# The last unit's weight tiles: two output tiles and one tile of A split ahead instead of two and three

## The chip, the cores and the metric

The kernel runs on the 8 cores of one Trainium2 chip, each core with a program of its own and no exchange between them. The metric is the time of one execution in microseconds (us), that of the slowest core. Each core has TensorE (matmul; its weight load is listed apart), VectorE (DVE), ScalarE (ACT), GpSimd (POOL) and SyncE (SP), which here only issues transfers.

## The reference

Two layers over x of shape 2 x 512 x 1024, each a cross attention and a feed-forward step:

```python
x = x + _L0_xattn_ref(_layernorm(x), ctx_4096, wq, wk, wv, wo, ln_w)
x = x + _L0_ffn_ref(_layernorm(x), W_base, b_base, W_router, A, B)
x = x + _L1_xattn_ref(_layernorm(x), ctx_4096, Wq, Wk, Wv, Wo)      # 32 heads of 128, 4 KV heads
x = x + _L1_ffn_ref(_layernorm(x), A_w, B_w, Wq_w, keys)            # 64 experts of rank 8, top 16
```

The change lies where the third line ends and the fourth begins. The last step is, for each row of x,

```python
scores = (x @ Wq_w.T) @ keys.T
top_vals, top_idx = jax.lax.top_k(scores, 16); gate = softmax over the 16, 0 elsewhere
z = (x @ A_w.T) * gate repeated 8 times
out = z @ B_w.T * 2
```

## The kernel before

**Precision.** Every product is made of three: each operand is split into a high part (fp32r, made by ScalarE with `hi`, L1390) and a low part (the rest, `operand - high`, made by VectorE with `lo`, L1797, or by GpSimd with its own `lo`, L1665). TensorE adds high x high (L893), high x low (L894) and low x high (L895) in `mm3`.

**The second attention.** Each core owns 128 rows of x. The 32 heads are done in 8 units (`NU`) of four heads, and each unit goes over 12 key blocks (`C1`). So there are 96 places, "slots", numbered `unit * 12 + block`; the last unit has slots 84 to 95. In a key block TensorE transposes the exponentials of the four heads (L1023), ScalarE and VectorE make high and low part (`ph`, `pl`), and two blocks later TensorE multiplies them with the values into one bank. Between the blocks lie the query tiles of a later unit and the output tiles (`wo`) of the unit before. The output of unit 6 is made in blocks 8, 9 and 11 of unit 7; the second half of its bank waits for an addition by VectorE (L2038).

**After the last block.** VectorE scales the last unit's result by the inverse sums (L2071, two halves of 256 columns; the inverses go through DRAM, L853 and L858). ScalarE makes the high parts (`ah<-act 128x256`), VectorE the low parts (`al<-act,ah 128x256`), TensorE the output of the last unit with `wo` tiles 0 to 3 (L1317, L1322, then 24 matmuls of 256 columns). VectorE adds it to x (L2084), takes mean and variance (L2088), subtracts the mean (L2092) and puts variance plus epsilon in `ve` (L2093). GpSimd makes `rstd` of it by a power (L1675). TensorE transposes the row (L1342), ScalarE and VectorE make its parts (`xh<-ps`, `xl<-ps`), and then follow router (L1349), the product with A (4 tiles), the gate, the product with B (4 tiles) and the final additions (L2124).

**The weight tiles.** A tile is 128 x 1024 fp32 (512 KB). It is loaded by SyncE into one of four raw places (`RAW`: `graw` 0 and 1, `x`, `graw_more`), and split into a high and a low part in one of 14 part places (`PART`), where TensorE reads them. For n, the tile's number from the start of the second attention, n = 60 to 63 are the last unit's output tiles, n = 64 to 67 the A tiles (`in_aw_dram`) and n = 68 to 71 the B tiles (`in_bw_dram`).

**What sets the order.** Each engine has one queue and works in program order. `SPLIT_AT[w]` is the slot in which ScalarE and GpSimd split tile w; `LATE_AT1` gives it by hand for the late tiles, and a tile with 96 or more is split behind the last unit: on ScalarE after the two high parts of the last output, but ahead of the high parts of the transposed row. `LOAD_AT[w]` is the slot in whose place SyncE issues the load; it follows from the split of the tile that had the same raw place before, and SyncE waits there until GpSimd has made that tile's low part:

```python
def load_g(w, src, cols=D):
    if before(RAW, w) is not None:
        wait(*split_done(before(RAW, w)))
```

A B tile has the raw place of the A tile with the same index (tile 71 that of tile 67). SyncE's own instructions keep their order under the change, only the slots of some loads differ.

Of the kernel before, what the change touches and what calls it, by code (L numbers as in the profile page):

```python
# [92 lines left out]
G_Z = G_L1 + len(TILES1)  # L93
G_BW = G_Z + 4
# [3 lines left out]


LATE_PART = {62: 10, 63: 9, 64: 11, 65: 12, 66: 13, 67: 5, 68: 2, 69: 0, 70: 1, 71: 3}  # L100
LATE_AT1 = {52: 67, 53: 68, 54: 70, 55: 72, 60: 84, 61: 85, 62: 88, 63: 90, 64: 92, 65: 94, 66: 95}


def raw_slot(w):
# [21 lines left out]
def before(ring, w):  # L126

    return max((v for v in range(w) if ring[v] == ring[w]), default=None)
# [21 lines left out]
for _n in range(NPRE, NG - G_L1):  # L150
# [4 lines left out]
    _free = 0 if _last is None else TILES1[TILE1_W.index(_last)][3] + 1  # L155
    _at = LATE_AT1.get(_n, NSLOTS if _n >= 60 else _use - (EARLY_LEAD if _early else LEAD))
    SPLIT_AT[_w] = max(_free, _at, SPLIT_AT.get(_w - 1, 0))
    LOAD_AT[_w] = max(SPLIT_AT.get(before(RAW, _w), -1) + 1, LOAD_AT.get(_w - 1, 0))
    assert _n not in LATE_AT1 or SPLIT_AT[_w] == LATE_AT1[_n]

# [34 lines left out]
def block_program(nc, x_in, ctxT, w_kv0, w_kv1, wq0, wo0, lnw, wbase, bbase, a0, b0, wr0,  # L195
                  wq1, wo1, aw, bw, wr1, keysT, out):
    ctx = ExitStack()
    with ctx:
# [403 lines left out]
        def _(sp):  # L602
# [279 lines left out]
            for k, (_, cols) in enumerate(FFN_OUT):  # L882

                wait(bw_added, k + 1)
                sp.dma_start(out[:, cols], x[:, 0, cols]).then_inc(out_stored, 16)
# [770 lines left out]
        def _(po):  # L1656
# [10 lines left out]
            def g_split(w):  # L1667
                po.wait_ge(g_hi, G(w))
                n = cols_of(w)
                lo(low_of(w)[:, 0:n // P, :], tiled(raw_of(w)[:, 0:n]), high_of(w)[:, 0:n // P, :]).then_inc(g_lo, 1)  # L1670


            def inv_root(i):
                po.wait_ge(ln_dve, (i + 1))
                po.tensor_tensor(rstd[:, :], ve[:, :], neghalf[:, :], ALU.pow).then_inc(ln_pool, 1)  # L1675
# [83 lines left out]
            for w in range(G_L1 + NPRE, NG):  # L1759
                if SPLIT_AT[w] >= NSLOTS:  # L1760
                    g_split(w)
                if w == G_BW:
                    inv_root(3)

        @block.vector
# [409 lines left out]
```

## Time and profile before

| | us |
|---|---|
| Median of 3 timed runs (lowest, highest) | 888.58 (887.51, 890.06) |
| Profiled execution, its own time | 889.69 |
| Its span on the slowest core, core 1 | 887.8 |
| Spans of cores 0 and 2 to 7 | 885.8, 885.0, 884.3, 884.5, 882.5, 882.2, 887.1 |
| TensorE busy on core 1 | 859.2 (97%) |
| VectorE, ScalarE, GpSimd busy on core 1 | 453.2, 439.6, 484.0 |

The profiled execution is one of its own beside the three. The spans of the cores differ by 5.6 us. TensorE is busy by its records nearly all the time up to 850 us; the last 40 us are a chain across engines.

### The profile page before, as it was taken

Reading aid. Unit: us, or ns where it says so; the run is one execution under the profiler, and the core shown is the slowest. Engines: PE = TensorE matmul, PEld = TensorE weight load, DVE = VectorE, ACT = ScalarE, POOL = GpSimd, SP = SyncE. Lnnn points to the kernel's source line nnn. Section 1 sums busy time; section 2 is a strip of 40 time slices with the busy share of each in tenths; the row PEclk is TensorE's granted clock in tenths of the full one; section 3 lists DMA queues with packets and bytes.
Section 4 is the critical chain, followed back from the end, with each engine's and each line's share of the span. In section 5 each row is a group of like instructions: output and inputs, shape, how many; then the busy total and the mean of one; then the engine's idle time right before and its main releaser. Section 6 shows DMA issues by size and latency. Waiting matters only on the chain.

```text
span 887.8 us, 11807 instructions; the slowest of 8 cores (882.2 to 887.8 us)
## 1 busy us (share of the span) xinstructions
PE 859.2 (97%) x4382; PEld 646.2 (73%) x4382; DVE 453.2 (51%) x703; ACT 439.6 (50%) x714; POOL 484.0 (55%) x236
## 2 busy tenths in 40 slices
PE   6999999999999999999999999999999999999977
PEld 6888865555655437888788888887788888887756
DVE  2645886777777433760503322145555555555563
ACT  3251266666656683412321133467577577575740
POOL 4634456766867632525444224865376685671862
PEclk9999999999999999999999999999999999999998
DMA  8666231112221024522421134575475766663550
GB/s 205 200 178 164 54 79 55 46 28 66 68 62 22 3 66 151 158 94 68 140 98 60 48 113 160 190 213 140 116 153 145 169 142 157 156 154 60 119 178 24
DMA packets 71978, 99.94 MB, mean 113 GB/s; under 512 B 19904, under 2 KB 35520, under 8 KB 71904
## 3 DMA queue, kind: packets, MB, share of 16 engines
q1 hardware_dynamic: 71920, 99.18, 42.7%
q8 instruction: 35, 0.57, 0.3%
q14 instruction: 23, 0.19, 0.1%
HBM read 85.24 MB, written 7.62 MB: 105 GB/s over the span
## 4 chain that ended last, share of the span: by engine, by line
PE 83%; DMA 4%; SPq 3%; POOL 3%; ACT 3%; issue 2%; DVE 2%; ACTq 0%; DVEq 0%; POOLq 0%
PE ps L893 18%; PE ps L895 17%; PE ps L894 17%; PE ps L1034 7%; PE ps L999 7%; PE ps L1055 6%; PE ps L1023 4%; PE ps L1073 3%; SPq L694 2%; ACT e L1584 1%; DMA x<-in_x_in_dram 1%; PE ps L957 1%; POOL esum L1710 1%; DMA x<-in_aw_dram 1%; POOL gl L1665 1%
## 5 line engine op out<-in xcount | busy, mean ns | idle before, releaser
L1665 POOL TENSOR_TENSOR gl<-graw,gh 128x1024 fp32r<-128x1024 f32 (+1 forms) x69 | 139.4, 2023 | 217.0 <-ACT gh L1390 217.0
L1876 DVE TENSOR_REDUCE half<-ps 128x1 f32<-128x512 f32 x256 | 161.1, 683 | 56.6 <-PE ps L999 56.0
L1390 ACT ACTIVATE gh<-graw 128x1024 fp32r<-128x1024 f32 (+1 forms) x69 | 62.8, 911 | 187.8 <-PE ps L895 176.8
L1483 ACT ACTIVATE ex<-ps 128x512 f32<-128x512 f32 x176 | 92.3, 609 | 50.3 <-PE ps L1034 49.3
L999 PE MATMUL ps<-kp,qp 96*128 96x512 f32 x256 | 109.5, 428 | 0.1
L1034 PE MATMUL ps<-qp,kp 98*128 98x512 f32 x256 | 102.8, 420 | 1.0 <-ACT ex L1483 0.6
L1797 DVE TENSOR_TENSOR pl<-ps,ph 128x512 fp32r<-128x512 f32 x96 | 65.3, 685 | 71.2 <-ACT ph L1390 70.9
L1390 ACT ACTIVATE ph<-ps 128x512 fp32r<-128x512 f32 x96 | 56.6, 597 | 73.6 <-PE ps L1023 73.5
L999 PEld LDWEIGHTS ps<-kp,qp 96*128 96x128 f32 x256 | 79.2, 309 | 17.9 <-DVE half L1876 5.9
L2012 DVE TENSOR_REDUCE nmax<-ps 128x1 f32<-128x1536 f32 x32 | 56.2, 1758 | 48.8 <-PE ps L895 48.8
L1034 PEld LDWEIGHTS ps<-qp,kp 98*128 98x128 f32 x256 | 48.7, 193 | 42.6 <-issue 21.0
L1023 PE MATMUL ps<-ident,e 128*128 128x128 f32 x384 | 56.8, 272 | 0.0
L1710 POOL TENSOR_TENSOR esum<-ex 128x1024 f32<-128x1024 f32 x20 | 47.0, 2384 | 17.2 <-PE ps L1073 16.7
L1023 PEld LDWEIGHTS ps<-ident,e 128*128 128x128 f32 x384 | 47.4, 140 | 12.3 <-issue 0.4
L1797 DVE TENSOR_TENSOR al<-act,ah 128x512 fp32r<-128x512 f32 (+1 forms) x18 | 28.8, 1608 | 52.8 <-ACT ah L1390 52.8
L1665 POOL TENSOR_TENSOR xl<-graw,xh 128x1024 fp32r<-128x1024 f32 x15 | 35.9, 2398 | 33.3 <-ACT xh L1390 33.3
L1584 ACT ACTIVATE e<-ps,nmax 128x1536 f32<-128x1536 f32 x32 | 49.2, 1539 | 4.2 <-DVE nmax L2012 4.2
L1710 POOL TENSOR_TENSOR esum<-more,ex 128x1024 f32<-128x1024 f32 x15 | 35.3, 2381 | 21.4 <-PE ps L1073 21.4
L893 PE MATMUL ps<-gh,xh 128*128 128x512 f32 x116 | 46.1, 397 | 0.0
L893 PE MATMUL ps<-ch,gh 128*128 128x512 f32 x96 | 38.3, 399 | 7.9 <-DVE cl L1779 6.7
L895 PE MATMUL ps<-gh,xl 128*128 128x512 f32 x116 | 45.3, 390 | 0.0
L894 PE MATMUL ps<-gl,xh 128*128 128x512 f32 x116 | 45.2, 389 | 0.0
(306 smaller groups left out, 2061.3 us busy)
## 6 DMA issues: line engine op xcount, KB each, us to landing
graw<-in_wo_dram SPq DMA_DIRECT2D x24, 512.0 KB, 5.2
graw<-in_wq_dram SPq DMA_DIRECT2D x22, 512.0 KB, 5.2
craw<-in_ctxT_dram SPq DMA_DIRECT2D x15, 512.0 KB, 4.7
graw<-in_w_kv_dram SPq DMA_DIRECT2D x24, 256.0 KB, 2.8
x<-in_wq_dram SPq DMA_DIRECT2D x9, 512.0 KB, 4.2
graw_more<-in_wq_dram SPq DMA_DIRECT2D x9, 512.0 KB, 5.2
qp<-qh SPq DMA_DIRECT2D x64, 64.0 KB, 2.0
graw<-in_wbase_dram SPq DMA_DIRECT2D x8, 512.0 KB, 3.6
```

What stands on the lines that cost most here:

```text
L893: pe.matmul(o, wh, mh, start=start, stop=False, skip_group_check=not check)
L894: pe.matmul(o, wh, ml, start=False, stop=False, skip_group_check=not check)
L895: return pe.matmul(o, wl, mh, start=False, stop=stop, skip_group_check=not check)
L999: pe.matmul(ps[:, item_bank(g, k), :], qp[0:NK0, g % 3, j, :].rearrange("p (n t) -> p t n", t=TT)[:, t, :], kp[0:NK0, g % 3, half * 512:(h ...
L1023: tr = pe.transpose(ps[:, bank, t * P:(t + 1) * P], e[:, t, c * P:(c + 1) * P], ident[:, :])
L1034: pe.matmul(ps[:, st_bank(n), :], kp[0:NK0 + 2, g % 3, c * P:(c + 1) * P], qp[0:NK0 + 2, g % 3, j, :], start=True, stop=True).then_inc(st_ ...
L1390: return sc.activation(o, i, ACT.Copy, scale=scale)
L1483: sc.activation(room0(g, j, u)[:, i * T:(i + 1) * T], ps[:, st_bank(c), :], ACT.Exp).then_inc(exp0_done, 1)
L1665: return po.tensor_tensor(o, i, h.bitcast(F32), ALU.subtract)
L1710: po.tensor_tensor(esum[:, j, :], room0(g, j, 2 * p), room0(g, j, 2 * p + 1), ALU.add).then_inc(pair_added, 1)
L1797: return v.tensor_tensor(o, i, h.bitcast(F32), ALU.subtract)
L1876: v.tensor_reduce(half0[:, g % 2, j, t, half:half + 1], ps[:, item_bank(g, k), :], X, ALU.max).then_inc(mx0_done, 1)
```

## The change

Tiles 62 and 63 (the last unit's output tiles 2 and 3) are split in slots 89 and 91 instead of 88 and 90, tile 64 (the first A tile) in slot 95 instead of 92, and tiles 65 and 66 (the second and third A tile) behind the last unit instead of in slots 94 and 95. GpSimd's power for the last normalisation, which stood behind the split of the first B tile (68), stands behind that of the third A tile (66).

```diff
-LATE_AT1 = {52: 67, 53: 68, 54: 70, 55: 72, 60: 84, 61: 85, 62: 88, 63: 90, 64: 92, 65: 94, 66: 95}
+LATE_AT1 = {52: 67, 53: 68, 54: 70, 55: 72, 60: 84, 61: 85, 62: 89, 63: 91, 64: 95}
...
             for w in range(G_L1 + NPRE, NG):
                 if SPLIT_AT[w] >= NSLOTS:
                     g_split(w)
-                if w == G_BW:
+                if w == G_Z + 2:
                     inv_root(3)
```

The loads whose slot moves with it are those of tiles 66 and 67 (slots 90 and 92 instead of 89 and 91), 68 (96 instead of 93), 69 (97 instead of 95) and 70 (97 instead of 96).

On ScalarE, from block 2 of the last unit on, the rows stood like this before. `ph` is the high part of a key block, `ah<-act 128x512` that of unit 6's output, `q1h` and `k1h` those of output tiles 2 and 3, `late` those of the first three A tiles, `ah<-act 128x256` those of the last unit's output, `xh<-graw_more` that of the fourth A tile:

```order
 L1390 ACTIVATE ph<-ps 128x512 x3
 L1390 ACTIVATE ah<-act 128x512
 L1390 ACTIVATE q1h<-x 128x1024
 L1390 ACTIVATE ph<-ps 128x512 x2
 L1390 ACTIVATE k1h<-graw_more 128x1024
 L1390 ACTIVATE ph<-ps 128x512 x2
 L1390 ACTIVATE late<-graw 128x1024
 L1390 ACTIVATE ph<-ps 128x512 x2
 L1390 ACTIVATE late<-graw 128x1024
 L1390 ACTIVATE ph<-ps 128x512
 L1390 ACTIVATE late<-x 128x1024
 L1390 ACTIVATE ah<-act 128x256 x2
```

The same place of ScalarE now:

```order
 L1390 ACTIVATE ph<-ps 128x512 x3
 L1390 ACTIVATE ah<-act 128x512
 L1390 ACTIVATE ph<-ps 128x512
 L1390 ACTIVATE q1h<-x 128x1024
 L1390 ACTIVATE ph<-ps 128x512 x2
 L1390 ACTIVATE k1h<-graw_more 128x1024
 L1390 ACTIVATE ph<-ps 128x512 x4
 L1390 ACTIVATE late<-graw 128x1024
 L1390 ACTIVATE ah<-act 128x256 x2
 L1390 ACTIVATE late<-graw 128x1024
 L1390 ACTIVATE late<-x 128x1024
```

All three `late` rows stand behind block 10, two of them behind the high parts of the last output. In both kernels the fourth A tile, the four B tiles and then the high parts of the transposed row follow.

On GpSimd, from the low parts of the three `late` tiles on, the difference is one row. `xl<-graw_more` is the low part of the fourth A tile, `gl_more` that of the first B tile, the last `gl` that of the third B tile:

```order
 L1665 TENSOR_TENSOR late<-graw,late 128x1024 x2
 L1665 TENSOR_TENSOR late<-x,late 128x1024
+L1675 TENSOR_TENSOR rstd<-ve,neghalf 128x4
 L1665 TENSOR_TENSOR xl<-graw_more,xh 128x8x128
 L1665 TENSOR_TENSOR gl_more<-graw,gh_more 128x1024
-L1675 TENSOR_TENSOR rstd<-ve,neghalf 128x4
 L1665 TENSOR_TENSOR gl<-graw,gh 128x1024
 L1665 TENSOR_TENSOR gl<-x,gh 128x1024
```

The power moved ahead of two low parts.

## Rows read from the trace of the kernel before

**Rows 1.** The page's head: span of the slowest core.

```profile
span 887.8 us, 11807 instructions; the slowest of 8 cores (882.2 to 887.8 us)
```

**Rows 2.** Chain that ended last, core 1: start us, us, what.

```profile
842.47 9.31 DMA x<-in_aw_dram
```

**Rows 3.** Timeline of ScalarE, core 1: start us, us, engine, line, operation, [idle before].

```profile
846.95 0.60 ACT L1390 ACTIVATE ph<-ps 128x512 fp32r<-128x512 f32 x1
851.81 1.06 ACT L1390 ACTIVATE late<-x 128x1024 fp32r<-128x1024 f32 x1 [4.26 <-DMA x<-in_aw_dram]
852.77 0.70 ACT L1390 ACTIVATE ah<-act 128x256 fp32r<-128x256 f32 x2
...
861.52 1.06 ACT L1390 ACTIVATE xh<-graw_more 128x1024 fp32r<-128x1024 f32 x1 [1.30 <-DMA graw_more<-in_bw_dram]
864.93 0.60 ACT L1390 ACTIVATE xh<-ps 128x512 fp32r<-128x512 f32 x1 [2.35 <-PE ps L1342]
```

**Rows 4.** Timeline of TensorE's matmuls, core 1.

```profile
845.84 0.60 PE L1023 MATMUL ps<-ident,e 128*128 128x128 f32 x4
847.00 0.50 PE L893 MATMUL ps<-gh,ah 128*128 128x512 f32 x1 [0.56 <-DVE x L2038]
...
851.68 0.39 PE L895 MATMUL ps<-gh,al 128*128 128x512 f32 x1
853.32 0.47 PE L1317 MATMUL ps<-xh,ah 128*128 128x512 f32 x1 [1.25 <-ACT ah L1390]
...
858.76 0.28 PE L893 MATMUL ps<-q1h,ah 128*128 128x256 f32 x1
...
861.50 0.28 PE L895 MATMUL ps<-k1h,al 128*128 128x256 f32 x1
863.78 1.97 PE L1342 MATMUL ps<-ident,act 128*128 128x128 f32 x8 [2.00 <-DVE act L2092]
```

**Rows 5.** Timeline of VectorE, core 1.

```profile
846.26 0.68 DVE L2038 TENSOR_TENSOR x<-ps,x 128x512 f32<-128x512 f32 x1
...
850.75 1.11 DVE L2071 TENSOR_TENSOR act<-ps,x 128x256 f32<-128x256 f32 x2 [2.48 <-PE ps L895]
853.20 4.93 DVE L1797 TENSOR_TENSOR al<-act,ah 128x256 fp32r<-128x256 f32 x2 [1.34 <-ACT ah L1390]
...
864.03 0.14 DVE L2093 TENSOR_SCALAR ve<-mv 128x1 f32<-128x1 f32 x1
...
885.06 0.48 DVE L2124 SCALAR_TENSOR_TENSOR x<-ps,t,x 128x256 f32<-128x256 f32 x1 [0.95 <-PE ps L1383]
```

**Rows 6.** Timeline of GpSimd, core 1.

```profile
852.94 2.37 POOL L1665 TENSOR_TENSOR late<-x,late 128x1024 fp32r<-128x1024 f32 x1 [2.98 <-ACT late L1390]
855.40 2.45 POOL L1665 TENSOR_TENSOR xl<-graw_more,xh 128x1024 fp32r<-128x1024 f32 x1
...
864.26 1.01 POOL L1675 TENSOR_TENSOR rstd<-ve,neghalf 128x4 f32<-128x4 f32 x1 [3.85 <-DVE ve L2093]
```

**Rows 7.** Timeline of SyncE's issues, core 1.

```profile
842.02 0.34 SPq L858 DMA_DIRECT2D x<-inv1s  x1
...
857.98 0.33 SPq L615 DMA_DIRECT2D graw_more<-in_bw_dram  x1
```

**Rows 8.** Transfers from 815 to 888 us, core 1: issues, KB each, median us to landing.

```profile
x<-inv1s SPq DMA_DIRECT2D x1, 256.0 KB, 7.8
```

**Rows 9.** TensorE of core 1 by windows: length, busy (matmuls), granted clock, DMA.

```profile
864.00:866.00 2.00, 1.74 (x8) 0.50 0.00 0
872.00:874.00 2.00, 2.00 (x6) 0.51 0.00 0
```

**Rows 10.** The same windows view of TensorE on core 4.

```profile
866.00:868.00 2.00, 1.70 (x19) 1.00 0.00 0
```

**Rows 11.** Timelines of ScalarE and VectorE on core 4, the tail's two ends.

```profile
864.93 1.08 ACT L1390 ACTIVATE xh<-ps 128x512 fp32r<-128x512 f32 x2 [1.99 <-PE ps L1342]
...
881.73 0.48 DVE L2124 SCALAR_TENSOR_TENSOR x<-ps,t,x 128x256 f32<-128x256 f32 x1 [0.95 <-PE ps L1383]
```

## The prediction

> **What bounds the kernel now.** The profiled execution took 889.69 us, with a span of 887.8 us on its slowest core, core 1 [rows 1]; the three timed runs have a median of 888.58 us, 1.1 us lower. I read the page first: TensorE is busy almost all the way, so only a stretch in which it stands still can give time back, or cost some. Then I read the chain of work that ended last. Over the last 60 us it leaves TensorE and goes through the load of a tail weight tile: the third tile of A, issued at 842.47, took 9.31 us to land [rows 2].
>
> Then I read the timelines of the engines one under the other. ScalarE works in program order. After the last key block's high part (846.95) it stands before the high part of that third A tile, waits 4.26 us for its load, starts it at 851.81 and only then makes the high parts of the last unit's output, at 852.77 [rows 3]. TensorE, which had issued its last matmul of the unit before at 851.68, could have gone on at 851.91 but starts the last output at 853.32 [rows 4]. VectorE's low parts of the same output then take 4.93 us for two small subtractions [rows 5]; over that time GpSimd is subtracting the third and the fourth A tile (852.94 and 855.40), and the two low parts come out as these two end [rows 6]. So the stretch from 852 to 859 is a stall of the output product, and its root is the early split.
>
> Behind it lies a second chain that this change touches: output, normalisation (the variance is ready at 864.03 + 0.14 = 864.17 [rows 5]), transposes, the high parts of the transposed row on ScalarE at 864.93 [rows 3], the router, the products with A, the gate, the products with B. ScalarE's queue has every remaining tile split ahead of those high parts; the last one starts at 861.52 [rows 3] and is over 2.4 us before it is missed. GpSimd takes the inverse root at 864.26, after 3.85 us of waiting [rows 6], when the low parts up to the first B tile are done.
>
> **The change part by part.** No work is added or removed; five high and low parts and one small power on GpSimd stand elsewhere.
>
> (a) Output tiles 2 and 3 one block later. Their low parts on GpSimd were held by GpSimd's queue or the load. ScalarE now makes the high part of block 5 before the first and that of block 7 before the second, instead of behind them.
>
> (b) The first A tile goes to the last block, so the high parts of blocks 8 to 10 come out as soon as they are transposed. In between VectorE has an addition on which TensorE waits: it runs at 846.26, after a low part that ScalarE held back [rows 5], and TensorE begins at 847.00 with 0.56 us idle; behind four transposes issued at 845.84 the next product could start some 0.36 us later, at 846.20 [rows 4]. With the blocks early, this addition is early too: gain 847.00 - 846.20 = 0.80 us. Nothing more is to be had in the blocks: TensorE is dense there.
>
> (c) The second and third A tile behind the output's high parts. TensorE's last matmul ahead of the output moves from 851.68 to 850.88, so the output could start at 851.11 instead of 853.32: beside (b), another 1.41 us (853.32 - 851.91). The scaling that it needs was at 850.75 and moves to 849.95 [rows 5], if the inverse sums are there: their load went out at 842.02 [rows 7] and took 7.8 us [rows 8], so 849.82. The high parts follow by 851.5, at 0.35 us each [rows 3]. GpSimd meanwhile: the first A tile's high part runs behind block 11, from some 846.9 to 847.9, its low part (2.4, as the two later ones [rows 6]) to 850.4; the next low part can't start before 851.5 + 1.06 = 852.5. The two low parts of the output want 851.1 to 852.1, inside that idle time, at about 0.5 us each (as the last 128x256 operation of the kernel, 0.48 [rows 5]). Then TensorE runs through: 12 matmuls of 512 columns at 0.234 (2.81 us) where it spent 858.76 - 853.32 = 5.44 [rows 4]: gain 2.63. The 24 narrow matmuls from 858.76 to 861.62 [rows 4] stay 2.86 us. Sum of the gains: 0.80 + 1.41 + 2.63 = 4.84 us, and the variance is ready at 859.33.
>
> (d) The inverse root two places earlier on GpSimd, and the loads behind it. This is the part that costs. Queued behind the power are now the low parts of the fourth A tile and of all four B tiles. GpSimd has the second and third A tile done by 852.5 + 2 x 2.45 = 857.4 and then waits for the variance until 859.33. The load of the last B tile goes into the slot of the fourth A tile, so SyncE can issue it only after that tile's low part; and ScalarE must have that B tile's high part out before the high parts of the transposed row. From variance to high parts: 0.09 to the power (864.17 to 864.26), 1.01 the power, 2.45 the low part [rows 6], 0.13 to the issue (857.85 to 857.98 [rows 7]), 3.54 to the landing (857.98 to 861.52), 0.96 until ScalarE starts the next (851.81 to 852.77 [rows 3]): 8.2 us, where it was 864.93 - 864.17 = 0.76. Loss 7.4 us.
>
> (e) The earlier B loads go out later (about 850.5, 855 and 857.7). Each has landed and is split before the last one lands; they cost nothing, as long as that one is last. The last low part on GpSimd ends near 872, as before, long before the B products.
>
> Net: 7.4 - 4.8 = 2.6 us later at the high parts of the transposed row, 867.5 instead of 864.93. What follows is a chain without cover. At the same clock the profiled execution would take 889.69 + 2.6 = 892.3 us.
>
> **The clock.** From the high parts of the row to the last addition core 1 took 864.93 to 885.54 = 20.6 us [rows 3, 5], core 4 took 864.93 to 882.21 = 17.3 us [rows 11]. The difference is the granted clock: core 1 has 0.50 from 864 and 0.51 still in 872 to 874, core 4 has 1.00 in 866 to 868 [rows 9, 10]. So 3.3 us hang on TensorE's clock, and before the change it fell on core 1, around transposes that followed a gap of 2.00 us [rows 4], and not on core 4. Now TensorE would stand still, all but those eight transposes, from 856.8 (861.62 - 4.84) until the router starts at about 868.8 (867.5 plus 0.6 for the high part, as for block 11's [rows 3], and an estimated 0.7 for the low part). I expect the half clock on every core, as bad as core 1's on the slowest. Core 1 already paid that, so on this profile it adds nothing; against the median, whose slowest core paid on average 1.1 us less, it may add most of that. The bounds are 888.58 + 2.6 = 891.2 and 892.3; I take 891.8.
>
> The page "TensorE: Matmul & The Clock Gate" of the Trainium skill (What's actually happening) says that the half rate is the default and that activity releases it. By it every core would begin the router at 1.2 GHz, and a tail like core 4's would be gone; by core 4's row alone the forecast would be 3.3 us lower.
>
> **The rivals.**
> 1. The forecast: gain and loss as above, half clock on the slowest core. 891.8, own range 890.7 to 893.5. Chance 0.60.
> 2. Not slower, the clock stays full through the tail on the slowest core, as on core 4: 889.69 + 2.6 - 3.3 = 889.0, within 0.3% of 888.58. For it speaks that three things must meet (gap, clock, slowest core); against it the long gap. It decides when the half clock costs the slowest core under about 2.2 us (891.25 - 889.0). A load of 3.0 us instead of 3.54 helps it a little. Chance 0.27.
> 3. The low parts of the output still meet GpSimd: if the first A tile's low part runs past 851.1, VectorE waits up to one subtraction (2.4 us), at most both, 4.9 less what PE covers: gain only 2.2. The time would be 892.3 + 2.6 = 894.9. Against it: 0.7 us of margin before, 0.4 behind. Chance 0.07. The page "SBUF — State Buffer" (Who interferes with whom) has the later of two such operations blocked fully, so it is a question of order, not of share.
> 4. The last B load isn't the hold: ScalarE splits it before the row is transposed, and the 4.8 us come through. 889.69 - 4.8 = 884.9, faster. This needs the fourth A tile's low part over before the variance. In the written order the power stands ahead of it, so I see no way but an error in my reading. Chance 0.04.
> 5. Neither gain nor loss reaches the end (another core decides, or the two are equal): 888.6. Chance 0.02.
>
> **How the numbers follow.** A measurement of this kernel can tell about 0.3% (2.7 us) from no change, so slower begins at 891.25. Case 1 lies mostly above it (0.53 of its 0.60, the rest just below), case 3 all above: slower 0.60. Cases 2 and 5 and the rest of case 1: same 0.36. Case 4: faster 0.04. The range reaches down to case 2's 889.0 and up past the worst of case 1: 889.0 to 893.8 leaves out case 4, most of case 3 and a part of case 2.
>
> **What would show it.** In the new profile: the high parts of the last output (128x256) start within 1 us of the scaling, the two low parts take about 1 us together, TensorE has no idle time over 0.5 us between the blocks and the last output. GpSimd's power comes before the fourth A tile's low part, and ScalarE's wait for the last B load is the longest of the tail, ending near 866.5, with the transposes already done at about 860. The chain that ended last runs through the power, that low part, SyncE and the last B load. The granted clock is 0.5 in the products with A on nearly all cores. I am wrong if the high parts of the row start before 865 (step d), if the low parts of the output take over 2 us (step c), or if the tail from the row's high parts to the end is under 18 us on the slowest core (the clock).

## The result and the profile after

| us | before | after |
|---|---|---|
| Median of 10 runs each | 888.43 | 892.72 |
| Profiled execution, its own time | 889.69 | 892.29 |
| Its span on the slowest core (core 1 in both) | 887.8 | 890.5 |

The changed kernel is slower: time after over time before is 1.0046, with a 95% interval of 1.0033 to 1.0059, some 4.1 us. One of the ten runs before and two of the ten after took 943 to 1008 us; they count in the medians and are left out of the ratio. The profiled execution alone is 2.6 us longer. The page's head, beside [rows 1]:

```profile
span 890.5 us, 11807 instructions; the slowest of 8 cores (886.0 to 890.5 us)
```

The chain that ended last, core 1 of the changed kernel (start us, us, what), beside [rows 2]:

```profile
860.57 1.01 POOL rstd L1675
861.58 2.32 POOL xl L1665
864.01 3.48 DMA graw_more<-in_bw_dram
867.53 0.94 issue
868.47 0.59 ACT xh L1390
869.08 0.70 DVE xl L1797
```

Read it as one sentence: power, low part of the fourth A tile, issue and load of the last B tile, its split on ScalarE (the 0.94 us before 868.47), and only then the row's high parts. Before, the chain reached the row's high parts 0.76 us behind the variance.

ScalarE of the same core (timeline: start us, us, engine, line, operation, [idle before]), beside [rows 3]:

```profile
843.78 1.06 ACT L1390 ACTIVATE k1h<-graw_more 128x1024 fp32r<-128x1024 f32 x1 [3.66 <-DMA graw_more<-in_wo_dram]
...
851.68 0.93 ACT L1390 ACTIVATE ah<-act 128x256 fp32r<-128x256 f32 x2 [2.59 <-DVE act L2071]
...
867.51 1.06 ACT L1390 ACTIVATE xh<-graw_more 128x1024 fp32r<-128x1024 f32 x1 [3.53 <-DMA graw_more<-in_bw_dram]
868.47 1.07 ACT L1390 ACTIVATE xh<-ps 128x512 fp32r<-128x512 f32 x2
```

The high parts of the last output now wait for the scaling and for nothing else. The price stands in the last two rows: the row was transposed by 861.18, and ScalarE reaches it at 868.47.

VectorE of the same core, beside [rows 5]:

```profile
846.57 0.68 DVE L2038 TENSOR_TENSOR x<-ps,x 128x512 f32<-128x512 f32 x1
...
851.04 1.12 DVE L2071 TENSOR_TENSOR act<-ps,x 128x256 f32<-128x256 f32 x2 [2.17 <-PE ps L895]
852.13 0.94 DVE L1797 TENSOR_TENSOR al<-act,ah 128x256 fp32r<-128x256 f32 x2
...
859.55 0.88 DVE L2092 TENSOR_SCALAR act<-x,mv 128x512 f32<-128x512 f32 x2
860.34 0.15 DVE L2093 TENSOR_SCALAR ve<-mv 128x1 f32<-128x1 f32 x1
```

The two low parts of the last output take 0.94 us where they took 4.93, and the variance is ready at 860.34 + 0.15 = 860.49 instead of 864.17.

GpSimd of the same core, beside [rows 6]:

```profile
849.16 2.40 POOL L1665 TENSOR_TENSOR late<-graw,late 128x1024 fp32r<-128x1024 f32 x1 [1.86 <-ACT late L1390]
853.64 2.41 POOL L1665 TENSOR_TENSOR late<-graw,late 128x1024 fp32r<-128x1024 f32 x1 [2.08 <-ACT late L1390]
856.01 2.41 POOL L1665 TENSOR_TENSOR late<-x,late 128x1024 fp32r<-128x1024 f32 x1
860.57 1.01 POOL L1675 TENSOR_TENSOR rstd<-ve,neghalf 128x4 f32<-128x4 f32 x1 [2.15 <-DVE ve L2093]
```

Between the first two of these rows GpSimd is idle from 851.56 to 853.64, and there VectorE's low parts (852.13 to 853.07) lie. TensorE, beside [rows 4]:

```profile
852.24 0.47 PE L1317 MATMUL ps<-xh,ah 128*128 128x512 f32 x1
...
860.09 1.09 PE L1342 MATMUL ps<-ident,act 128*128 128x128 f32 x8 [2.00 <-DVE act L2092]
869.83 0.34 PE L1349 MATMUL ps<-xh,wrp 128*48 128x128 f32 x1 [8.65 <-DVE xl L1797]
```

There is no idle time ahead of the last output now, and one of 8.65 us ahead of the router. Granted clock of TensorE, core 1 and then core 4 (columns: stretch, its length, PE busy, PEclk, DMA share, GB/s), beside [rows 9, 10]:

```profile
872.00:874.00 2.00, 2.00 (x6) 0.50 0.00 0
874.00:876.00 2.00, 2.00 (x6) 0.58 0.00 0
876.00:878.00 2.00, 2.00 (x11) 1.00 0.00 0
```

```profile
866.00:868.00 2.00, 1.62 (x15) 0.50 0.00 0
...
870.00:872.00 2.00, 2.00 (x10) 0.98 0.00 0
```

All eight cores now have the 1.2 GHz level (0.50) at the start of the router; before, cores 3, 4 and 5 did not.

One core is not the kernel. I cut the end of every profiled execution in four pieces and took the mean over its eight cores; the experiments below are read from this table. "Scaling" is the start of L2071, with its latest start over the cores beside it; the last column is the end of the last addition (L2124) on the core where it is latest.

| kernel | scaling starts, mean | latest | scaling to variance | variance to row's high parts | row's high parts to end | latest end |
|---|---|---|---|---|---|---|
| before | 850.72 | 852.13 | 12.94 | 0.35 | 18.59 | 885.54 |
| after | 849.49 | 851.45 | 9.46 | 7.88 | 19.03 | 888.19 |
| e2 power only | 850.57 | 853.94 | 11.16 | 7.90 | 19.93 | 891.86 |
| e1 power back | 848.82 | 850.99 | 12.52 | 2.16 | 20.29 | 887.20 |
| e3 row first | 848.52 | 849.79 | 9.48 | 0.36 | 19.38 | 879.71 |
| e12 wait only | 849.06 | 850.59 | 9.47 | 0.33 | 19.32 | 880.67 |
| e10 row first, power back | 849.17 | 851.90 | 12.51 | -1.68 | 22.38 | 885.26 |
| e5 collide | 848.29 | 849.27 | 11.53 | 7.88 | 19.30 | 889.46 |
| e6 kept busy | 849.07 | 850.44 | 9.47 | 8.13 | 17.27 | 885.49 |
| e8 wo later only | 850.52 | 853.77 | 12.84 | 0.35 | 18.66 | 884.76 |
| e4 third only | 850.19 | 854.28 | 10.42 | 2.02 | 19.71 | 887.23 |
| e7 third, row first | 850.39 | 853.70 | 10.52 | 0.43 | 18.77 | 882.87 |
| e9 third, wo later | 851.35 | 856.50 | 10.44 | 1.73 | 19.23 | 886.95 |
| e11 e9, row first | 850.35 | 853.76 | 10.41 | 0.54 | 18.57 | 884.01 |

The first two rows are the result in one line: -1.23, -3.48, +7.53, +0.44, together 3.3 us later.

### The profile page after: what moved, and what is told of

Its sections match the earlier page's. It is cut to its first block, busy times and chain, and to the rows that moved or that the text cites. A ratio compares the mean times of both kernels' runs of the same rounds, so it can differ in the third digit from the quotient of the medians.

```text
span 890.5 us, 11807 instructions; the slowest of 8 cores (886.0 to 890.5 us)
## 1 busy us (share of the span) xinstructions
PE 859.1 (96%) x4382; PEld 647.2 (73%) x4382; DVE 447.1 (50%) x703; ACT 439.7 (49%) x714; POOL 483.6 (54%) x236
## 4 chain that ended last, share of the span: by engine, by line
PE 88%; issue 3%; ACT 3%; POOL 2%; DMA 2%; DVE 1%; SPq 0%; ACTq 0%; DVEq 0%; POOLq 0%
PE ps L893 19%; PE ps L895 19%; PE ps L894 19%; PE ps L999 8%; PE ps L1034 7%; PE ps L1055 6%; PE ps L1023 4%; PE ps L1073 3%; ACT e L1584 1%; PE ps L957 1%; DMA graw_more<-in_wo_dram 1%; POOL esum L1710 1%; POOL gl L1665 1%; DMA craw<-in_ctxT_dram 1%; DVE nmax L2012 0%
## 5 line engine op out<-in xcount | busy, mean ns | idle before, releaser
L1710 POOL TENSOR_TENSOR esum<-ex 128x1024 f32<-128x1024 f32 x20 | 47.1, 2386 | 17.2 <-PE ps L1073 16.7
L1797 DVE TENSOR_TENSOR al<-act,ah 128x512 fp32r<-128x512 f32 (+1 forms) x18 | 26.1, 1456 | 51.5 <-ACT ah L1390 51.4
```

The source lines that it names most:

```text
L1710: po.tensor_tensor(esum[:, j, :], room0(g, j, 2 * p), room0(g, j, 2 * p + 1), ALU.add).then_inc(pair_added, 1)
L1797: return v.tensor_tensor(o, i, h.bitcast(F32), ALU.subtract)
```

## The experiments

Ratios are time over the time of the kernel before, run on the same chip, with the 95% interval. Line numbers below the edit shift by the lines that it adds.

**e2, the power alone.** The kernel before, with only the power moved.

```diff
-                if w == G_BW:
+                if w == G_Z + 2:
                     inv_root(3)
```

> The kernel before with only the power moved ahead of the fourth A tile's low part; all splits as before. Theory A: without the 4 us won at the last output, the whole loss shows: variance at 864, the row's high parts 8 us later at 872, so 7 to 7.5 us more: 895.5 to 896.5, ratio 1.0080 to 1.0090. Theory B: the power stands in time in which GpSimd waits anyway, so nothing changes: ratio 1.000.

Measured: 1.0079 [1.0052, 1.0106]. ScalarE, then GpSimd, of core 1, its slowest:

```profile
870.39 1.06 ACT L1390 ACTIVATE xh<-graw_more 128x1024 fp32r<-128x1024 f32 x1 [9.82 <-DMA graw_more<-in_bw_dram]
871.36 1.07 ACT L1390 ACTIVATE xh<-ps 128x512 fp32r<-128x512 f32 x2
```

```profile
863.69 1.01 POOL L1675 TENSOR_TENSOR rstd<-ve,neghalf 128x4 f32<-128x4 f32 x1 [7.81 <-DVE ve L2093]
```

GpSimd stands still for 7.81 us before the power while four of the five low parts behind it could run (their high parts are ready by 860.6), and ScalarE pays 9.82 us for the last B load. The cost of step (d) is there without any of the split changes: 7.90 us from variance to the row's high parts, as in the changed kernel. The table also shows a gain: scaling to variance 11.16 instead of 12.94, since the fourth A tile's low part no longer falls into the output.

**e1, the power back.** The changed kernel with the power behind tile 68 again, that is, the new splits alone.

```diff
-                if w == G_Z + 2:
+                if w == G_BW:
                     inv_root(3)
```

> The changed kernel with GpSimd's power put back behind the first B tile's low part; the tile splits stay as changed. Theory A (the power ahead of the fourth A tile's low part holds the load of the last B tile, and that tile's split on ScalarE holds the transposed row): the low part of the fourth A tile runs at about 857.5 to 860, the last B load goes out at 860 and lands at 863.5, the row's high parts start at 864.5, some 0.5 us earlier than before the change. Time 887.5 to 889, ratio to before 0.999 to 1.001. Theory B (the late splits and late loads of the A and B tiles cost the time themselves, wherever the power stands): 891 or more, ratio 1.003 or more.

Measured: 1.0013 [0.9993, 1.0032]; not distinguishable from the kernel before. Core 6, its slowest, ScalarE, the same wait in the chain that ended last, then TensorE:

```profile
865.36 1.06 ACT L1390 ACTIVATE xh<-graw_more 128x1024 fp32r<-128x1024 f32 x1 [1.37 <-DMA graw_more<-in_bw_dram]
866.32 1.06 ACT L1390 ACTIVATE xh<-ps 128x512 fp32r<-128x512 f32 x2
```

```profile
860.79 4.55 DMA graw_more<-in_bw_dram
```

```profile
863.49 1.12 PE L1342 MATMUL ps<-ident,act 128*128 128x128 f32 x4 [1.83 <-DVE act L2092]
```

The row is transposed by 864.61, and ScalarE still reaches it only at 866.32, behind the last B tile. So the hold of step (d) is shorter here, not gone: 2.16 us from variance to high parts in the mean, 1.43 to 2.88 on the eight cores, against 0.35 before. GpSimd makes the low parts of the second, third and fourth A tile in one row (853.59 to 860.67) and only then can the last B load go out. With the new splits that row starts behind the output's high parts, wherever the power stands. In the mean over the cores (sums of the table) the row's high parts start at 863.50, against 864.01 before and 866.83 in the changed kernel. That is the 0.5 us expected. The tail behind them is then 1.70 us longer than before (20.29 against 18.59): six of the eight cores take 20.8 to 21.0 us, at the lower clock, and this takes back more than was won.

VectorE and GpSimd of the same core show one thing more:

```profile
859.52 3.92 DVE L2092 TENSOR_SCALAR act<-x,mv 128x512 f32<-128x512 f32 x2
```

```profile
858.33 2.34 POOL L1665 TENSOR_TENSOR xl<-graw_more,xh 128x1024 fp32r<-128x1024 f32 x1
860.63 2.53 POOL L1665 TENSOR_TENSOR gl_more<-graw,gh_more 128x1024 fp32r<-128x1024 f32 x1
```

Subtracting the mean takes 3.92 us where the changed kernel needs 0.88. Its two halves end 0.3 us behind GpSimd's two low parts (860.67 and 863.16), in the pattern of the 4.93 us in [rows 5] and [rows 6]. The collision that the new splits took from the output's low parts comes back one step later. In the changed kernel GpSimd was waiting for the variance at that time. Here the slow subtraction costs nothing by itself, as ScalarE waits for the last B load anyway; what it costs where the row goes first, e10 and e12 show.

**e3, the row ahead of the last two B tiles.** The changed kernel; ScalarE makes the row's high parts before it splits the third and fourth B tile. No work differs.

```diff
-            for w in range(G_L1 + NPRE, NG):
+            for w in range(G_L1 + NPRE, G_BW + 2):
                 if SPLIT_AT[w] >= NSLOTS:
...
                 hi(xh[:, 4 * i:4 * i + 4, 0:P], ps[:, OWN_T + i, :].rearrange("p (c n) -> p c n", n=P)).then_inc(own_hi, 1)
+            for w in range(G_BW + 2, NG):
+                g_split(w)
```

> The changed kernel, power as changed, but ScalarE makes the high parts of the transposed row ahead of the third and fourth B tile's splits instead of behind them. Theory A: the row no longer waits for the last B load; it starts at about 861.3 instead of 868.5 (when the second B tile's split is over), 7 us gained: 885 to 886, ratio to before 0.996 to 0.9975; the B tiles' low parts end at 872 to 874, just in time for the B product. A rival (C): GpSimd's low parts, held by the power, are needed by the products with A (fourth tile) or B and take the hold over: 888 or more.

Measured: 0.9947 [0.9928, 0.9966], the fastest kernel of the study: 4.7 us under the kernel before. Core 5, its slowest, ScalarE, VectorE and GpSimd:

```profile
859.40 1.09 ACT L1390 ACTIVATE xh<-ps 128x512 fp32r<-128x512 f32 x2
...
866.06 1.06 ACT L1390 ACTIVATE xh<-graw_more 128x1024 fp32r<-128x1024 f32 x1 [3.28 <-PE ps L895]
```

```profile
858.17 0.88 DVE L2094 TENSOR_SCALAR act<-x,mv 128x512 f32<-128x512 f32 x2
```

```profile
859.19 1.01 POOL L1677 TENSOR_TENSOR rstd<-ve,neghalf 128x4 f32<-128x4 f32 x1 [2.19 <-DVE ve L2095]
```

The row's high parts come 0.36 us behind the variance (mean), and the last B tile's split at 866.06 delays nobody. So the whole loss of the change hung on the order of ScalarE's queue behind one late load, and the gains of step (c), 9.48 instead of 12.94, come through. The mean end is 8.1 us ahead of the changed kernel's: this wait gives 7.5, an earlier start of the scaling, which the edit doesn't touch, 1.0, and the tail is 0.4 longer.

**e12, the wait without the power.** e3, with the power behind tile 68, but GpSimd still waiting for the variance at the early place.

```diff
                 if w == G_Z + 2:
+                    po.wait_ge(ln_dve, 4)
+                    po.sem_inc(pool_steps, 1)
+                if w == G_BW:
                     inv_root(3)
```

> As the run with the row first and the power as changed (0.9947), but in the power's early place GpSimd only waits for the variance; the power itself stands behind the first B tile, as in the run that took 0.9988. Theory F (the early place is a fence: it keeps GpSimd's subtractions off while VectorE subtracts the mean, which takes 0.88 us with the fence and 3.9 us without): the subtraction of the mean takes 0.88 us here and the ratio is that of the fenced run, 0.993 to 0.9965. Theory G (the early result of the power is what counted): the subtraction is beside the point and the ratio stays at 0.9975 to 1.000.

Measured: 0.9949 [0.993, 0.9968], as e3. Core 3, its slowest, VectorE and GpSimd:

```profile
859.12 0.88 DVE L2097 TENSOR_SCALAR act<-x,mv 128x512 f32<-128x512 f32 x2
```

```profile
860.24 2.36 POOL L1667 TENSOR_TENSOR xl<-graw_more,xh 128x1024 fp32r<-128x1024 f32 x1 [2.28 <-DVE ve L2098]
...
864.88 1.01 POOL L1677 TENSOR_TENSOR rstd<-ve,neghalf 128x4 f32<-128x4 f32 x1
```

When the power runs (864.88 here, 859.19 in e3) doesn't matter. The wait keeps GpSimd from subtracting while VectorE subtracts the mean; what that is worth, e10 shows.

**e10, neither.** e3 with power and wait behind tile 68: the edits of e3 and of e1 together.

> The changed kernel with the row's high parts ahead of the last two B tiles (as the run that took 0.9947 of the time before), and the power back behind the first B tile. If that run's row started when the variance was ready and nothing of the power's wait reached the end, no difference: 0.9935 to 0.9960. If the power's place still cost something there (low parts late for the B product), 0.992 to 0.994.

Measured: 0.9988 [0.9975, 1.0002], outside what was expected. Core 4, its slowest, VectorE, then ScalarE:

```profile
860.40 3.95 DVE L2094 TENSOR_SCALAR act<-x,mv 128x512 f32<-128x512 f32 x2
```

```profile
862.62 0.60 ACT L1390 ACTIVATE xh<-ps 128x512 fp32r<-128x512 f32 x1 [1.18 <-PE ps L1342]
865.56 0.60 ACT L1390 ACTIVATE xh<-ps 128x512 fp32r<-128x512 f32 x1 [2.35 <-PE ps L1342]
```

The first half of the row comes early (hence the -1.68 in the table), but the second comes 2.9 us behind it, as slow as the subtraction that feeds it. Between e10 and e12 lies nothing but one wait on GpSimd, and 0.4% of the time. Of the 4.2 us between their mean ends in the table, 3.0 lie between scaling and variance, where the subtraction is, and 1.1 between the variance and the end.

**e5, the collision restored.** The changed kernel with the second A tile split in slot 95 too, so that its low part again meets the output's.

```diff
-LATE_AT1 = {52: 67, 53: 68, 54: 70, 55: 72, 60: 84, 61: 85, 62: 89, 63: 91, 64: 95}
+LATE_AT1 = {52: 67, 53: 68, 54: 70, 55: 72, 60: 84, 61: 85, 62: 89, 63: 91, 64: 95, 65: 95}
```

> The changed kernel with the second A tile split in slot 95 too, behind the first, so that its low part on GpSimd lies over the two low parts of the last output on VectorE. Theory P (an operation of VectorE with both inputs in SBUF waits for GpSimd's running subtraction): the two low parts take about 4 us instead of 0.94, the variance and all behind it come 1.5 to 2.2 us later: 894 to 895, ratio to before 1.006 to 1.0075. Theory Q (the 4.9 us before the change came from the late load of the third A tile alone): the low parts stay at 1 us and the time at 892.5, ratio 1.0046.

Measured: 1.0069 [1.0044, 1.0094], as expected; the interval overlaps that of the changed kernel (1.0033 to 1.0059), so what the collision costs is read from the traces. Core 6, its slowest, VectorE, then GpSimd:

```profile
850.37 2.47 DVE L1797 TENSOR_TENSOR al<-act,ah 128x256 fp32r<-128x256 f32 x2
```

```profile
847.46 4.76 POOL L1665 TENSOR_TENSOR late<-graw,late 128x1024 fp32r<-128x1024 f32 x2 [3.77 <-ACT late L1390]
```

VectorE's pair ends at 852.84, just behind GpSimd's pair (852.22). On two cores the low parts take about 2.5 us, on the other six about 4.7, against 0.94 without the collision; scaling to variance is 11.53 instead of 9.46. So step (c) gained by GpSimd's idle time over the two low parts, not by the earlier start alone.

**e6, TensorE kept busy in the gap.** The changed kernel with 34 matmuls behind the transposes, into a bank that is free; their result isn't used.

```diff
+            for _ in range(34):
+                pe.matmul(ps[:, OWN_ZT, :], v1h[:, 0, :], v1h[:, 0:4, :].rearrange("p c n -> p (c n)"), start=True, stop=True)
```

> The changed kernel with 34 matmuls of 512 columns added on TensorE behind the transposes of the row (about 7.5 us at 2.4 GHz, into a bank that is overwritten later; their result is not used), in time in which TensorE stands still. If the half clock behind that gap costs the slowest core 2.5 to 3.3 us, the time falls to 889.3 to 890.3, ratio to before 1.001 to 1.002, with the granted clock at 1.00 in the product with A. If the clock does not hang on the gap: 892.5, ratio 1.0046, and if the added matmuls run at half clock they end after the row is there and the time rises by up to 3 us.

Measured: 1.0021 [1.0008, 1.0033], against 1.0046 for the changed kernel. Core 6, TensorE's timeline and windows:

```profile
860.37 8.00 PE L1346 MATMUL ps<-v1h 128*128 128x512 f32 x34
```

```profile
870.00:872.00 2.00, 2.00 (x19) 1.00 0.00 0
872.00:874.00 2.00, 2.00 (x9) 1.00 0.03 8
```

With the engine busy the granted clock stays at 1.00 (2.4 GHz), and the tail takes 17.2 to 17.3 us on all cores instead of 18.5 to 19.9. The half clock costs the changed kernel some 2.2 us (0.25%), 1.8 us in the mean tail. The two intervals only touch, so the size is rough; the tails of all eight cores are clear.

**e8, part (a) alone.** The kernel before with output tiles 2 and 3 one block later.

```diff
-LATE_AT1 = {52: 67, 53: 68, 54: 70, 55: 72, 60: 84, 61: 85, 62: 88, 63: 90, 64: 92, 65: 94, 66: 95}
+LATE_AT1 = {52: 67, 53: 68, 54: 70, 55: 72, 60: 84, 61: 85, 62: 89, 63: 91, 64: 92, 65: 94, 66: 95}
```

> The kernel before with only output tiles 2 and 3 of the last unit split one block later (slots 89 and 91); everything else as before. The prediction costed this part at nothing. Theory D: on the slowest core ScalarE stands before one of these tiles' loads while a key block's high part is ready behind it, so the move is worth 0.5 to 2 us: ratio 0.998 to 0.9995. Theory E (nothing): the stall on the third A tile behind it hides it: ratio 1.000 within its interval.

Measured: 1.0001 [0.9987, 1.0016]. Part (a) by itself costs and gives nothing that can be measured.

**e4, the third A tile alone.** The kernel before, with tile 66 behind the last unit.

```diff
-LATE_AT1 = {52: 67, 53: 68, 54: 70, 55: 72, 60: 84, 61: 85, 62: 88, 63: 90, 64: 92, 65: 94, 66: 95}
+LATE_AT1 = {52: 67, 53: 68, 54: 70, 55: 72, 60: 84, 61: 85, 62: 88, 63: 90, 64: 92, 65: 94}
```

> The kernel before with only the third A tile split behind the last unit (first and second in slots 92 and 94 as before, power as before). Theory A: the last output's high parts no longer wait for that tile's load and its low parts no longer meet GpSimd, so the variance is ready 4 us earlier; the last B load goes out at 858 as before, lands at 861.5, and the row's high parts start at 862.5 instead of 864.9: 2.4 us gained, 885.5 to 886.5, ratio 0.997 to 0.998. Rival: the gain needs all the moves of the change (the first A tile in slot 95 too), then less than 1 us is gained.

Measured: 1.0017 [0.9999, 1.0036]; the gain did not come. Core 5, its slowest, VectorE, then ScalarE:

```profile
862.79 1.86 DVE L2092 TENSOR_SCALAR act<-x,mv 128x512 f32<-128x512 f32 x2
```

```profile
865.36 1.06 ACT L1390 ACTIVATE xh<-graw_more 128x1024 fp32r<-128x1024 f32 x1 [1.53 <-DMA graw_more<-in_bw_dram]
866.32 1.07 ACT L1390 ACTIVATE xh<-ps 128x512 fp32r<-128x512 f32 x2
```

The output is quicker (scaling to variance 10.42 instead of 12.94), but the mean subtraction now meets the end of a low part (1.86 us instead of 0.88), and ScalarE waits for the last B load: 2.02 us from variance to the row's high parts. In the mean these start 1.4 us earlier than before the change, and the tail behind them is 1.1 us longer (19.71 against 18.59), so that, as in e1, hardly anything is left at the end.

**e7, e9, e11: what e4 lacks.** Three kernels start from e4. e7 adds the row-first edit of e3. e9 adds part (a), without row first. e11 adds both.

> Only the third A tile behind the last unit, power as before, and the row's high parts on ScalarE ahead of the last two B tiles. Theory A: both holds gone, the row's high parts start 0.8 us after the variance, at 860.2 instead of 864.9: 4.7 us gained, 883.5 to 884.5, ratio 0.9945 to 0.996. Rival C: GpSimd's low parts of the last B tiles come too late for the B product and give part of it back: 885 to 887.

> Output tiles 2 and 3 one block later and the third A tile behind the last unit; first and second A tile in slots 92 and 94, power as before. If the run with the third A tile alone lost its gain to a stall in blocks 5 to 7 (theory D), it comes out here: the row's high parts 2.4 us earlier than before the change, ratio 0.996 to 0.998. If not, it stays at 1.000 to 1.002.

> Output tiles 2 and 3 one block later, the third A tile behind the last unit, the row's high parts ahead of the last two B tiles, power as before. Theory D: the 0.35% between the run with the row first on the changed splits (0.9947) and that on the third tile alone (0.9982) is part (a), the later output tiles, so it comes out at 0.994 to 0.996. If the first A tile's place (slot 95) matters instead, it stays at 0.997 to 0.999.

Measured: e7 0.9982 [0.997, 0.9994], less than expected; e9 1.0008 [0.9994, 1.0021] and e11 0.9982 [0.9965, 0.9998], both without the gain by part (a). Row first is worth some 0.3% on top of e4 and of e9, by taking away the wait for the last B load. Part (a) adds nothing to e7, as it added nothing to the kernel before. All stay above e3's 0.9947, and what they lack is in the table: the scaling starts later than in e3, and the mean subtraction is still disturbed (1.8 us and more instead of 0.88, 10.4 to 10.5 us from scaling to variance against 9.5).

The first of these can be read across all kernels. Seven (before, e2, e4, e7, e8, e9, e11) split the first A tiles in slots 92 and 94; their latest core starts the scaling at 852.1 to 856.5, 854.0 in the mean. The other seven have the first A tile in slot 95, and their latest core starts at 849.3 to 851.9, 850.6 in the mean. The means over all cores are 850.6 and 848.9. The mechanism is visible in the kernel before on a core that the prediction did not look at, core 3, on ScalarE and on TensorE:

```profile
845.48 1.06 ACT L1390 ACTIVATE late<-graw 128x1024 fp32r<-128x1024 f32 x1 [3.98 <-DMA graw<-in_aw_dram]
846.45 1.06 ACT L1390 ACTIVATE ph<-ps 128x512 fp32r<-128x512 f32 x2
```

```profile
848.40 0.50 PE L893 MATMUL ps<-gh,ah 128*128 128x512 f32 x1 [2.76 <-DVE x L2038]
```

ScalarE stands 3.98 us before the first A tile's load, with the high parts of two blocks queued behind it, and TensorE loses 2.76 us. Each kernel has one profiled execution here, and they come from different chips, so the size is rough; yet the two groups do not overlap, neither in the latest core nor in the mean. No kernel here moves the first A tile alone.

## Why the prediction was right, and where it was off

It gave 891.8 us, a range of 889.0 to 893.8 and slower as the likeliest; the runs gave 892.72 and slower. It forecast 3.2 us more than the median before, and the runs gave 4.1. Rival 1 came true. Rivals 2 (full clock), 3 (low parts still meet GpSimd), 4 (the B load isn't the hold) and 5 (nothing) didn't.

- **(a), nothing:** right; e8 is 1.0001 [0.9987, 1.0016].
- **(b), 0.80 us: the mis-sized term.** On core 1 it can't be seen at all: the addition that it speaks of runs at 846.57 instead of 846.26 and the scaling at 851.04 instead of 850.75; ahead of it ScalarE had stood 3.66 us before output tile 3's load. In the mean over the cores the scaling is 1.23 us earlier, and the comparison of the two groups of kernels, which is no experiment on this term alone, puts the places of the first A tiles at about 1.7 us in the mean and 3.4 us on the latest core. The prediction sized the term from core 1's timeline alone, where TensorE lost only 0.56 us at that place; "nothing more is to be had in the blocks" does not hold on core 3.
- **(c), 1.41 + 2.63 = 4.04 us:** right in mechanism and size. Scaling to variance on core 1 went from 13.42 to 9.45, a gain of 3.97. The two low parts took 0.94 us (about 1 foretold). e5 restores the collision and loses 2.07 us of it.
- **(d), 8.2 us instead of 0.76:** right. Core 1 has 7.98 (860.49 to 868.47), in the steps foretold: 0.08 to the power, 1.01, low part to 863.88, issue at 864.01, landing at 867.51 and 0.96 to the row. e2 shows the cost by itself, e3 shows that it reaches the end only through ScalarE's order.
- **(e), the other B loads:** right on the path. ScalarE waits for them (3.47 and 1.78 us) while it would wait for the last one anyway; in e3 and e12 the loads keep their order and nothing is lost.
- **Net:** 2.6 us later at the row's high parts was foretold. Core 1 has 3.54 (864.93 to 868.47), the difference being (b) that did not show there; the mean over the cores is 2.8. That the profiled execution as a whole is 2.6 us longer, the very figure foretold, is luck: core 1's row came 0.94 us later than that, and its tail was 0.89 us shorter (below).
- **The clock:** half on every core when the router starts, as foretold. The Trainium skill's "TensorE: Matmul & The Clock Gate" (What's actually happening) says that without activity the level falls back. The trace agrees: 0.50 on eight cores of eight. Tails are now 18.5 to 19.9 us, closer together, where they were 17.3 to 20.6. "As bad as core 1's" was a little too much: core 1's own went from 20.61 to 19.72.

Two things behind the sum matter more for the next edit. First, the prediction put the 7.4 us of (d) under the power's new place "and the loads behind it", and the two can't be told apart by it. Moved alone (e2) the power brings 7.55 us between variance and high parts in the mean. Put back (e1) it takes only 3.3 us off the row's start, since the new splits by themselves keep GpSimd, and with it the last B load, late.

Second, what the prediction did not see: it took the early power for pure loss. In fact its wait also keeps GpSimd from subtracting while VectorE subtracts the mean. Without that wait the subtraction takes 3.9 us, and once the row goes first this reaches the end: e10 comes out at 0.9988 where e12 has 0.9949. The Trainium skill, "SBUF — State Buffer" (Who interferes with whom), names `tensor_scalar` among the instructions that can enter a 2-port mode and then block against GpSimd. The traces of e1, e10 and e12 agree: 3.92 and 3.95 us with GpSimd subtracting, 0.88 with GpSimd waiting. The prediction used the page for the two-input low parts only.

Still open: how much of the 4.1 us of the ratio, against 2.6 between the two profiled executions, is (b) varying from execution to execution, and the exact worth of (b), as each kernel has one trace and none moves the first A tile alone. Open is also why three cores kept the full clock before, across the same 2 us gap after which others lost it.

## What to carry to other kernels

When an in-order engine serves both a prefetch pipeline and the critical chain, look at what is queued ahead of the chain's next instruction and ask which load each of those items waits for: here two tile splits that nobody needed before the products with B cost 7.5 us, and putting them behind the chain turned 1.0046 into 0.9947. When two engines slow each other, a collision that is removed at one instruction can come back at the next one; check the next few small operations of the chain, and keep a wait that happens to protect them. Count the tail's clock with the gain: in e1 and e4 an earlier row was followed by a tail that was 1.7 and 1.1 us longer. Size a term that hangs on a load from all cores, not from the slowest one in one trace.

## What the hardware showed that I had not expected

- A subtraction with a per-partition scalar on VectorE (two of 128x512, one input in SBUF) takes 0.88 us alone and 3.92 us beside GpSimd's subtractions, 4.5 times as long; when it meets only the end of one, 1.86 us. Each half ends 0.3 us behind one of GpSimd's operations, in e1 on core 6: the first takes 1.43 us, behind one that was already running, the second 2.57 us, beside a whole one of 2.53.
- Adding 34 unused matmuls to TensorE's 8.65 us gap makes the kernel faster, 1.0046 to 1.0021: the granted clock stays at 1.00, and the tail behind it is 1.8 us shorter.
- A wait can be worth time by itself: e10 and e12 differ by a wait on GpSimd, and e12 is 0.4% faster.
